# A fused attention and expert kernel: attention products in 32-column blocks, and the preparation of the batches moved

## What was changed

The values of a head now stand in 32 columns of their own, with two columns of ones, and the products of four heads go to four blocks of 32 rows of the result bank. The order of the heads in the units changes with it (`head_of`), and the products of units 0 to 3 are made in pairs (in units 4 and 5). The result then leaves the bank (`out_of_bank`), is turned token by token in four transposes (`turn_weighted`), divided there with 32 reciprocals for each token (`normalize`), turned back in two transposes (`turn_back`) and copied (`attended`). The ring of probabilities holds 8 units in place of 4. The preparation of batch i+2 lies in units 0 to 5 in place of 3 to 7, and a helper keeps the last reader of MISC. The two filling steps become a written-out stretch that prepares batches 0 and 1 together, each with banks of its own, and a step -1 with the maxima of batch 0 alone; four products of 512 columns stand ahead of it in place of two, and two products ahead of the last `finish` are dropped. The transfers of the row maxima, and half of one of batch 0, are issued by ScalarE's queue.

```diff
-WARM_MAXIMA = 2
-WARM_FINISH = 2
+WARM_MAXIMA = 4
-RING = 4
+RING = 8
+TILE = 32
+WEIGH = {4: (0, 1), 5: (2, 3), 6: (4,), 7: (5,)}
...
-        vst = sb("vst", [P, 2, TT, H, P])
+        vst = sb("vst", [P, 2, TT, H, TILE])
...
+        def head_of(slot):
+
+            return 8 * (slot // 8) + 2 * (slot % 4) + slot // 4 % 2
...
         def weigh(pe, b, par, u):
...
             if u == 0:
-                wait(pe, av_sb, b)
+                wait(pe, attn_ok, b)
                 pe.wait_ge(v_sb, b + 1)
-            for j in range(2):
-                h = 2 * u + j
-                out = weighted(b)[:, h // 8]
-                pe.matmul(out, vst[:, par, 0, h, :], probs[:, u % RING, T * j:T * j + T], start=(h % 8 == 0),
-                          stop=False, skip_group_check=True)
-                ins = pe.matmul(out[:, P:T], vst[:, par, 1, h, :], probs[:, u % RING, 2 * T + P * j:2 * T + P * j + P],
-                                start=False, stop=(h % 8 == 7), skip_group_check=True)
+            first = T * (u // 4)
+            for key, (at, n, from_) in enumerate(((0, T, 0), (P, P, 2 * T))):
+                for j in range(2):
+                    slot = 2 * u + j
+                    q = TILE * (slot % 4)
+                    ins = pe.matmul(AV[q:q + TILE, first + at:first + T], vst[:, par, key, head_of(slot), :],
+                                    probs[:, u, from_ + n * j:from_ + n * j + n], start=(slot < 4 and key == 0),
+                                    stop=(slot >= 12 and key == 1), skip_group_check=True)
             ins.then_inc(av_pe, 1)
+
+        def turn_weighted(pe, b):
+
+            pe.wait_ge(av_sb, b + 1)
+            for t in range(TT):
+                for r in range(2):
+                    at = P * (2 * t + r)
+                    ins = pe.transpose(AV[:, at:at + P], avs[:, T * r + P * t:T * r + P * t + P], ident[:])
+            ins.then_inc(turned_pe, 1)
+
+        def turn_back(pe, b):
+
+            pe.wait_ge(nat_ok, b + 1)
+            for t in range(TT):
+                ins = pe.transpose(AV[:, P * t:P * t + P], nat[:, P * t:P * t + P], ident[:])
+            ins.then_inc(back_pe, 1)
...
+        def out_of_bank(act, b):
+
+            act.wait_ge(av_pe, UNITS * (b + 1))
+            wait(act, turned_pe, b)
+            act.activation(avs[:], AV, ACT.Copy).then_inc(av_sb, 1)
+
+        def attended(act, b):
+
+            act.wait_ge(back_pe, b + 1)
+            wait(act, fin_pe, b)
+            act.activation(attnT[:], AV[:, 0:T], ACT.Copy).then_inc(attn_ok, 1)
...
-        def sums_inverse(dve, b, c):
-
-            dve.wait_ge(av_sb, b + 1 if c < 2 or has(b + 1) else b + 2)
-            dve.reciprocal(rec[:, P * c:P * c + P], avs[P // 2:P, P * c:P * c + P]).then_inc(rec_ok, 1)
-
-        def normalize(dve, b, c):
-
-            dve.wait_ge(rec_ok, 4 * b + c + 1)
-            wait(dve, fin_pe, b)
-            n, at = c // 2, P * (c % 2)
-            dve.tensor_tensor(attnT[64 * n:64 * n + 64, at:at + P], avs[0:P // 2, P * c:P * c + P],
-                              rec[:, P * c:P * c + P], ALU.mult).then_inc(attn_ok, 1)
+        def normalize(dve, b):
+
+            dve.wait_ge(turned_pe, b + 1)
+            wait(dve, nat_ok, b)
+            of = AV.rearrange("p (n c) -> p n c", c=TILE)
+            dve.reciprocal(rec[:].rearrange("p (n g) -> p n g", g=2), of[:, :, 2 * DH:2 * DH + 2]).then_inc(rec_ok, 1)
+            dve.wait_ge(rec_ok, b + 1)
+            dve.tensor_tensor(nat[:].rearrange("p (n g d) -> p n g d", g=2, d=DH),
+                              of[:, :, 0:2 * DH].rearrange("p n (g d) -> p n g d", g=2),
+                              rec[:].rearrange("p (n g d) -> p n g d", g=2, d=1).broadcast_to([P, H, 2, DH]),
+                              ALU.mult).then_inc(nat_ok, 1)
...
-            for i, par in steps(-2, B):
+            features(pe, 0)
+            latents(pe, 0)
+            queries(pe, 0)
+            features(pe, 1)
+            turn_latents(pe, 0)
+            latents(pe, 1)
+            keys(pe, 0)
+            values(pe, 0)
             pe.wait_ge(x1_ok, 4)
+            queries(pe, 1)
+            turn_latents(pe, 1)
+            keys(pe, 1)
+            keep_warm(WARM_MAXIMA, 3)
+            for i, par in steps(-1, B):
                 for u in range(UNITS):
                     if has(i):
                         scores(pe, i, par, u)
                     if u == 1 and has(i):
                         turn_maxima(pe, i, par, 1)
-                    if u == 2 and has(i + 1):
+                    if u == 2 and has(i) and has(i + 1):
                         values(pe, i + 1)
-                    if u == 3 and has(i + 2) and has(i):
-                        prep_pe_step(pe, i + 2, 0)
-                    if u == 5 and has(i - 1) and has(i):
-                        finish(pe, i - 1)
-                    if u == 6 and has(i + 2):
-                        prep_pe_step(pe, i + 2, 3)
-                    if u >= 2 and has(i):
-                        weigh(pe, i, par, u - 2)
+                    if u == 3 and has(i) and has(i + 2):
+                        queries(pe, i + 2)
+                    if u == 4 and has(i) and has(i + 2):
+                        turn_latents(pe, i + 2)
+                    if u == 5 and has(i) and has(i + 2):
+                        keys(pe, i + 2)
+                    if u == 6 and has(i + 1):
+                        turn_maxima(pe, i + 1, 1 - par, 0)
+                    if u in WEIGH and has(i):
+                        for unit in WEIGH[u]:
+                            weigh(pe, i, par, unit)
                     if u < 2 and has(i - 1):
                         weigh(pe, i - 1, 1 - par, UNITS - 2 + u)
-                    if u == 4 and has(i + 2):
-                        prep_pe_step(pe, i + 2, 2)
                     for b, _ in due(i, u, par, 5, (B, 1), (B, 3)):
                         places(pe, b)
+                    if u == 4 and has(i - 1) and has(i):
+                        finish(pe, i - 1)
...
                     if u >= 2 and has(i + 1):
-                        maxima(pe, i + 1, 1 - par, 2 * (u - 2))
-                        maxima(pe, i + 1, 1 - par, 2 * (u - 2) + 1)
-                    if (u == 6 or u == 3 and has(i)) and has(i + 2):
-                        prep_pe_step(pe, i + 2, u - 2)
+                        for v in (2 * (u - 2), 2 * (u - 2) + 1):
+                            maxima(pe, i + 1, 1 - par, v)
+                    if u == 0 and has(i) and has(i + 2):
+                        features(pe, i + 2)
+                    if u == 1 and has(i) and has(i + 2):
+                        latents(pe, i + 2)
+                    if u == 2 and has(i - 1) and has(i):
+                        turn_weighted(pe, i - 1)
+                    if u == 3 and has(i - 1) and has(i):
+                        turn_back(pe, i - 1)
```

More of the change, by code:

```diff
@@ L142, in build, with pairs_of, small, q_bank @@
         AV = PS[:, 6, :]
-        def blocks(a, first):
-            return bass.AP(a.tensor, a.offset + first, [list(a.ap[0]), [P * H // 2, 2 * TT], [P + DH, H // 2], [1, DH]])
+        def head_of(slot):
+            return 8 * (slot // 8) + 2 * (slot % 4) + slot // 4 % 2
+        def pairs_of(a, first, apart, n):
+            return bass.AP(a.tensor, a.offset + first, [list(a.ap[0]), [2 * TILE, TT * H // 2], [apart, 2], [1, n]])
         MISC = PS[:, 7, :]
+        def small(b):
+            return PS[:, 6, :] if b == 1 else MISC
+        def q_bank(b):
+            return (PS[:, 4, :], PS[:, 0, :])[b] if b < 2 else MISC
+        def k_bank(b):
+            return (PS[:, 5, :], PS[:, 1, :])[b] if b < 2 else MISC
         def tile_of(a, b, t=0, n=1):
@@ L334, in settle, with stack, m_row @@
                 eng.sem_inc(settled, 1)
[L336 to L340, removed]
+        def stack(eng, b, n, first=0, last=4):
+            wait(eng, sc_pe, UNITS * (b - STACKS + 1))
+            eng.wait_ge((q_ok, k_ok)[n], b + 1)
+            for c in range(first, last):
                 part = c // 2 if n == 0 else c % 2
[L343 to L349, removed]
+                eng.dma_start((qs, ks)[n][DH * c:DH * c + DH, b % STACKS, :, :], parts[:, b % 2, n, part, :]).then_inc(
+                    stack_in[b % 2], 16)
+        def m_row(eng, b, half):
+            eng.wait_ge(m_neg, 2 * b + half + 1)
+            wait(eng, sc_pe, UNITS * (b - STACKS + 1))
+            eng.dma_start(qs[4 * DH:SROWS, b % STACKS, 8 * half:8 * half + 8, :], mneg[:, half, :]).then_inc(
+                m_in[half], 16)
         def pad(eng, half):
@@ L375, in _ @@
                 sp.dma_start(sorted_rows[at:at + P], blank[:]).then_inc(pad_in, 16)
[L376 to L386, removed]
+            stack(sp, 0, 0)
+            stack(sp, 0, 1, 0, 2)
+            stack(sp, 1, 0)
+            stack(sp, 1, 1)
+            for b in range(2, B):
+                stack(sp, b, 0)
+                stack(sp, b, 1)
             pad(sp, 0)
@@ L426, in prep_act @@
```

(219 more changed lines are left out.)

284 lines of the change are left out of this document (102 added, 182 removed).

## The program it belongs to

```python
def mla_attention(x, Wq, Wdkv, Wuk, Wuv, Wo, ln_g, ln_b):      # N_HEADS = 16, HEAD_DIM = 8
    q = (x @ Wq.T).reshape(b, t, N_HEADS, HEAD_DIM).transpose(0, 2, 1, 3)
    latent = layernorm(x @ Wdkv.T, ln_g, ln_b)
    k = (latent @ Wuk.T).reshape(...).transpose(0, 2, 1, 3)
    v = (latent @ Wuv.T).reshape(...).transpose(0, 2, 1, 3)
    q, k = apply_rope(q), apply_rope(k)
    scores = jnp.einsum('bhqd,bhkd->bhqk', q, k) / np.sqrt(HEAD_DIM)
    scores = jnp.where(causal, scores, -jnp.inf)
    attn = jax.nn.softmax(scores, axis=-1)
    out = jnp.einsum('bhqk,bhkd->bhqd', attn, v).transpose(0, 2, 1, 3).reshape(b, t, D_MODEL)
    return out @ Wo.T
...
x = x + mla_attention(rmsnorm(x, norm1_w), ...)
x = x + moe(rmsnorm(x, norm2_w), gate_w, gate_b, W1, b1, W2, b2)
```

## Baseline

| | before |
|---|---|
| median of 3 runs | 368.09 us (367.27 to 368.73) |
| profiled execution | 368.73 us, span 366.8 us |
| PE busy | 309.3 us (84%) |
| PEld busy | 218.4 us (60%) |
| DVE busy | 211.9 us (58%) |
| POOL busy | 165.8 us (45%) |
| ACT busy | 122.7 us (33%) |
| products of `weigh` (L741 and L743) on PE | 82.1 and 50.2 us in 512 instructions |
| reciprocals (L1096) on DVE | 30.1 us in 32 instructions |

### One profiled run, no edit

How to read it: one execution, slowest core, us unless ns; L and a number is a source line. 1 busy time by engine, 2 the same in 40 slices (tenths; PEclk the granted TensorE clock), 3 DMA queues, 4 the chain that set the end, 5 groups by cost and what they waited for, 6 DMA issues and landing times. The chain is left out here.

```text
span 366.8 us, 6470 instructions
## 1 busy us (share of the span) xinstructions
PE 309.3 (84%) x1894; PEld 218.4 (60%) x1910; DVE 211.9 (58%) x597; ACT 122.7 (33%) x290; POOL 165.8 (45%) x342
## 2 busy tenths in 40 slices
PE   1758675789999999899899899899899974788893
PEld 1423362344667767677677677677667852387883
DVE  3868243175165685685685685784754675155552
ACT  1012122212423525524534534534334421233330
POOL 8598122010431534437437437336236364146664
PEclk9989955555599999999999999999999997999998
DMA  8900211102101101102102102102100012232210
GB/s 276 354 1 1 63 41 29 29 7 34 20 0 31 30 9 21 31 13 45 32 16 48 27 9 57 24 20 48 23 2 31 2 44 83 75 95 85 86 53 17
DMA packets 18509, 17.51 MB, mean 48 GB/s; under 512 B 2080, under 2 KB 16416, under 8 KB 18352
## 3 DMA queue, kind: packets, MB, share of 16 engines
q1 hardware_dynamic: 15104, 9.04, 11.7%
q10 hardware_dynamic: 2000, 4.96, 3.8%
q0 software_dynamic: 1376, 3.16, 2.6%
HBM read 8.77 MB, written 4.29 MB: 36 GB/s over the span
## 5 line engine op out<-in xcount | busy, mean ns | idle before, releaser
L573 POOL TENSOR_SCALAR_AFFINE_SELECT arena<-arena 128x256 f32<-128x256 f32 x128 | 51.3, 425 | 115.0 <-ACT arena L486 114.3
L741 PE MATMUL PS<-arena,vst 128*128 128x256 f32 x256 | 82.1, 403 | 1.6 <-POOL arena L573 1.3
L486 ACT ACTIVATE arena<-PS 128x768 f32<-128x768 f32 x64 | 51.8, 810 | 91.7 <-PE PS L727 86.8
L1111 DVE TENSOR_REDUCE mx<-PS 128x2 f32<-128x512 f32 x64 | 42.7, 685 | 24.6 <-PE PS L762 24.3
L743 PEld LDWEIGHTS PS<-arena,vst 128*128 128x128 f32 x256 | 49.8, 195 | 7.1
L743 PE MATMUL PS<-arena,vst 128*128 128x128 f32 x256 | 50.2, 278 | 0.0
L741 PEld LDWEIGHTS PS<-arena,vst 128*128 128x128 f32 x256 | 39.5, 195 | 6.0 <-POOL arena L573 1.5
L1096 DVE RECIPROCAL rec<-avs 64x128 f32<-64x128 f32 x32 | 30.1, 945 | 12.8 <-ACT avs L502 10.4
L760 PE MATMUL PS<-ks,qs 32*128 32x256 f16 x128 | 26.9, 293 | 10.7 <-DMA ks<-parts 6.6
L1114 DVE TENSOR_REDUCE mx<-PS 128x4 f32<-128x512 f32 x32 | 22.0, 687 | 23.6 <-remote 21.6
L1036 PE MATMUL PS<-second,vst 128*128 x152 | 32.1, 299 | 0.7 <-ACT vst L549 0.7
(11 more groups left out here) (204 smaller groups left out, 551.8 us busy)
## 6 DMA issues: line engine op xcount, KB each, us to landing
vst<-sorted_rows SPq DMA_DIRECT2D x19, 128.5 KB, 2.1
qs<-parts SPq DMA_DIRECT2D x32, 64.0 KB
ks<-parts SPq DMA_DIRECT2D x32, 64.0 KB
w<-pack ACTq DMA_DIRECT2D x1, 1040.5 KB, 9.6
X<-x SPq DMA_DIRECT2D x4, 256.0 KB, 8.6
second<-pack ACTq DMA_DIRECT2D x4, 256.0 KB, 10.3
w<-pack ACTq DMA_DIRECT2D x1, 674.0 KB, 7.4
sorted_rows<-blank SPq DMA_DIRECT2D x5, 128.5 KB, 5.7
```

What stands on the lines that cost most here:

```text
L486: act.activation(probs[:, u % RING, :], EX[u % 2][:, 0:CHUNK], ACT.Exp, scale=SCALE).then_inc(exp_ok, 1)
L573: pool.affine_select(out=blocks, in_=blocks, compare_op=ALU.is_ge, fill=0.0, base=0, pattern=[[0, 2], [1, P]], channel_multiplier=-1).then ...
L741: pe.matmul(out, vst[:, par, 0, h, :], probs[:, u % RING, T * j:T * j + T], start=(h % 8 == 0), stop=False, skip_group_check=True)
L1111: dve.tensor_reduce(mx[:, par, 1, 4 * g + 2 * r:4 * g + 2 * r + 2], bank.rearrange("p (h k) -> p h k", h=2), AX_X, ALU.max).then_inc(max_o ...
```

## Expected

TensorE was taken to bind the attention steps; seven and a half steps at 2 us saved give 15, the filling step 3.5, the experts nothing: 368 less 18.5, predicted as 349 us, between 334 and 368.

## Timing with the edit

The kernel now needs 11.8% more time.

The changed kernel takes 424.85 us (median; 411.37 to 427.34) against 368.84 us before: slower, with a ratio of 1.118 (95% interval 1.110 to 1.126). Ten of its twelve executions took 423.9 us or more, at a mean granted clock of 0.62 to 0.64, and two took 411.4 and 411.8 us, at 0.66; the ratio goes by those two, and the execution profiled here is one of the ten (423.94 us, span 422.2 us). The kernel before had a mean granted clock of 0.91 in its profile.

A forecast was written before the change was run, and what follows sets the result against it.

The forecast's parts named there:

- That TensorE binds: Attention steps: TensorE sets their length, busy 25.54 of 27 us, at the full clock of 2.4 GHz.
- What the narrow products save: Products of probabilities and values in attention steps: 0.42 us a head in place of 0.65, 3.7 us a step saved.
- The sum: Whole kernel: 368 us less 18.5, from 15 us in the attention steps and 3.5 us in the filling step.
- What a step is then worth: Attention steps: 2 us saved in each after added transposes and waits; seven and a half steps give 15 us.
- The filling step: From first maxima to first scores: 17.5 us, about 11 alone but starting some 3 later, so 3.5 us won.
- The step that failed: the clock: Attention steps: TensorE's full clock of 2.4 GHz was assumed to hold; its loss was named as a way to end slower.
- the 0.21 for slower: Whole kernel: chance 0.21 of ending slower, by a lost clock (some 440 us) or no overlap (about 376 us).
- the warning: Attention steps: thinner products may lose TensorE's clock, as 18.14 busy us of 23 left it at 0.50; some 440 us.
- the transposes and waits: Attention steps: six added transposes cost at most 1.3 us, the longer chain through one shared bank some 0.4 us.

## Afterwards

### Why the prediction was wrong

The main cause: with the change, TensorE ran the attention steps at 1.2 GHz in place of 2.4. The granted clock of a full step fell from 1.00 to 0.50 (0.55 in one), its length grew from 27.3 to 37.9 us while TensorE was busy for 35.9 of them, and the steps together lost 54 of the 55 us by which the profiled span grew. With two full-width products added in each unit (an eighth of a step), and some between the first maxima, whose results nothing uses, 7.7 us of work a step, the clock stayed at 1.00 and the changed kernel took 373.87 us in place of 411 to 427. The narrow products are the larger part of why the clock was lost: with them filled out to 128 columns again and nothing added, the clock of the steps was 0.84 to 1.00 and the time 391.71 us.

**That TensorE binds.** Right, before and after. TensorE, taken to be what sets the length of a step, was 95% busy in a step before and 95% after; the added work of the run above filled it to 98%.

**What the narrow products save.** The direction was right and the size too small. The sum went by 0.42 us a head in place of 0.65, at full clock. Measured at full clock, in the run with two products added in each unit: four heads in 0.95 us and two in 0.78, and a step has two groups of the first kind and four of the second, 5.0 us against 10.4. So at least 5.4 us a step are saved and not 3.7: read the same way, from one group's start to the next work's, two heads of the kernel before took 1.31 to 1.51 us (from 161.47 and from 172.03), and the 10.4 take 1.3 for all. The Trainium skill, "TensorEngine Tiling (Array Packing)", Theoretical Speedup, gives up to 4 times for 32 columns. Here four heads gained 2.7 times (2.6 us to 0.95) and two 1.7 times (1.3 to 0.78); at about half the clock four gained 3.5 times (5.03 us to 1.45).

**What a step is then worth.** At full clock the forecast was 2 us less than 27.3. The steps that held the clock support more: 28.9 us with 7.7 added, 26.0 with 3.8 added, 24.2 with 1.9 added, so about 21 to 22 us without it, an estimate from these three that takes the added products to have filled no waits. No run held the clock throughout without added work, so what the change would gain then is not measured.

**The filling step.** Forecast: 3.5 us won, by making the first maxima without a preparation between them. The first scores did come 5.9 us earlier (83.18 us against 89.07), but at 1.2 GHz the first step gave it all back: the first output projection started at 133.63 against 133.79. With added products between the first maxima alone, which kept the clock at full until about 91 us, the kernel took 429.19 us, so this stretch decided nothing.

**The step that failed: the clock.** The sum took the 1.00 of the steps before for the steps after, and put the loss of the clock among the ways it might end otherwise, with a price near the truth (steps of 36 us, 440 us in all; 37.9 and 411 to 427 were measured) and a share of the 0.21 for slower. The step was set too short, yet the total too long: 72 us more is eight full steps at 9 us, and the last steps are shorter and lost less. The prediction named one half of the warning, the stretch with the first maxima, busy 18 of 23 us at 0.50. It did not use the other half: the clock rose at about 101 us, behind the first full-width products of probabilities, and these were the products to be narrowed. With them filled out to 128 columns again and all else of the change kept, the clock fell among the first maxima as in the changed kernel, but rose to 1.00 at the end of the first sixteen instructions of these products (5.03 us at 0.53); with the narrow ones the same heads took 1.45 us, and the clock stayed at 0.50 for the whole step. The Trainium skill, "TensorE: Matmul & The Clock Gate", Part 1, says that the default state is throttled and that activity releases it. The trace agrees in so far as the clock rose behind dense wide products, but a busy time of 95% in the profile went with 1.2 GHz.

**What else the change costs.** With the wide products the kernel was still 22 us slower than before (ratio 1.059), and its first four steps took 31 to 34 us. In one of 32.8 us TensorE idled 2.1 us more than before, with waits for VectorE on the shared bank and on the divided result, and the clock was 0.95. The sum had set the transposes and waits at 1.7 us a step. The fifth and the sixth step of this kernel, at a clock of 1.00, took 1.2 and 3.1 us more than before (27.04 us against 25.84, and 23.32 against 20.24), so the size was roughly right; of the 26.7 us that its steps lost in all, 22.0 lie in the first four, which ran below full clock. Two unused products added in units 2 and 3, where the change leaves no products of probabilities, did not cure that: 398.66 us with wide products and 397.34 with narrow ones, with single steps at full clock and others not. Why the clock still dips with wide products is open; a wait of 0.85 us stands ahead of one of the falls, which is not shown to be its cause.

### What to carry to other kernels

Before making TensorE's products narrower, read the granted clock of the stretches and what TensorE did ahead of each rise: if the products that are to shrink are that work, price the stretch at both clocks and take the slow one as a main case, not as a tail. A busy share of 95% stood here beside either clock. To tell a lost clock from a longer chain, add full-width products whose result nobody uses: if the kernel gets faster by having more to do, it was the clock.

### What the runs showed of the hardware that was not expected

- Products in 32-column blocks overlapped better than assumed: at 1.2 GHz, 16 instructions for four heads took 1.45 us, less than the 2.6 us of four heads with 128 columns at 2.4 GHz, and 5.03 us for four with 128 columns at a clock of 0.53.
- The clock fell while TensorE was at work: at about 79.7 us in the changed kernel, among score products of 32 rows, after 5.4 us in which it had idled 0.9. TensorE then stayed busy at 1.2 GHz for step after step: 238 of the 250 us from 90 to 340, with one short rise of the clock.
- Work that nothing uses made a kernel at least 37 us faster (411.37 us, its shortest execution, to 373.87), which brought it to within 0.7% of the kernel before.
